# TensorE issues the score matmuls of the next unit before the last tasks of a slot, in two attention layers

### What does this kernel compute?

```python
def attention_0(x, adj):                 # 8 heads of 48, scale 48 ** -0.5, bias = adj
    q, k, v = (split_heads(x @ w + b) for w, b in ((wq, bq), (wk, bk), (wv, bv)))
    attn = softmax(einsum('bhqd,bhkd->bhqk', q, k) * scaling + adj[:, None], axis=-1)
    return einsum('bhij,bhjd->bhid', attn, v).merge_heads() @ wo + bo

def attention_1(x, adj):                 # 12 heads of 32, scale 384 ** -0.5, bias = adj + adj
    q, k, v = x @ Wq.T, x @ Wk.T, x @ Wv.T + bv      # split into heads
    scores = einsum('bqhd,bkhd->bhqk', q, k) * scale + (adj + adj)[:, None]
    scores = where(any(scores != 0, axis=-1, keepdims=True), scores, -inf)
    p = nan_to_num(softmax(scores, axis=-1))
    return einsum('bhqk,bkhd->bqhd', p, v).merge_heads() @ Wo.T + bo

def layer_0(x, adj):
    a = rmsnorm(x + attention_0(x, adj), alpha1, gamma1)
    return rmsnorm(a + silu(a @ w1 + b1) @ w2 + b2, alpha2, gamma2)   # feed-forward of 1536

# x (16, 512, 384), adj (16, 512, 512), both float32
x = layernorm(x + layer_0(x, adj))
x = layernorm(x + attention_1(x, adj))
```

### What was edited?

In every slot but the first of all, `score` of the slot's own unit is no longer called at its start. The score matmuls of the next unit (of the next batch's unit 0 in the last slot) are called in the slot before, after transposes 2 and 3 and before the last fillers. Nothing else changes: the work, the buffers, the semaphores and the programs of the other engines are as before.

```diff
@@ -737,7 +737,7 @@
                     b, n = (i, s - 1) if s else (i - 1, NU - 1)
                     old = s <= NU and not (first and s == 0)
                     fill = fillers(i, s)
-                    if s < NU:
+                    if first and s == 0:
                         score(i, s)
                     if not L.between:
                         weigh_slot(i, par, s)
@@ -752,6 +752,10 @@
                     if old:
                         transposed(b, n, 2)
                         transposed(b, n, 3)
+                    if s < NU - 1:
+                        score(i, s + 1)
+                    elif s == NU - 1 and not last:
+                        score(i + 1, 0)
                     for kind, of, idx in fill[mid:]:
                         task(kind, of, idx, claim(i, par, (kind, idx, s)))
```

### Where does the old version spend its time?

The page is one execution under the profiler, slowest core; times in us unless marked ns, Lnnn a source line. Parts: engine busy times, 40 slices in busy tenths (PEclk is TensorE's granted clock), DMA queues, the critical chain, the costliest instruction groups (busy, mean ns, idle before and its releaser), DMA issues. The chain is left out here.

```text
span 3714.8 us, 73689 instructions
## 1 busy us (share of the span) xinstructions
PE 3437.4 (93%) x22304; PEld 2576.3 (69%) x22304; DVE 2013.7 (54%) x5674; ACT 2169.8 (58%) x5133; POOL 1390.0 (37%) x1722
## 2 busy tenths in 40 slices
PE   7999999999999969999999996999898989889996
PEld 5776767676677658888888884666666666666664
DVE  3544545454455535555555554666565656556664
ACT  4565656565556634444444444777666767666775
POOL 2343333343333420101110112455555555555555
PEclk9999999999999979999999998999999999999998
DMA  2021111111111031111111112011111111111100
GB/s 96 13 75 39 38 39 38 38 47 65 40 38 38 18 118 43 51 63 64 51 59 59 68 43 96 13 38 48 38 55 38 39 39 42 39 47 39 38 18 27
DMA packets 103353, 175.74 MB, mean 47 GB/s; under 512 B 4288, under 2 KB 83392, under 8 KB 102976
## 3 DMA queue, kind: packets, MB, share of 16 engines
q1 hardware_dynamic: 102976, 171.21, 13.5%
HBM read 120.86 MB, written 37.75 MB: 43 GB/s over the span
## 5 line engine op out<-in xcount | busy, mean ns | idle before, releaser
L355 ACT ACTIVATE a_probs<-a_neg_s,a_neg_max 128x512 f32<-128x512 f32 x1280 | 914.0, 717 | 633.8 <-DVE a_neg_max L482 633.8
L482 DVE CUSTOM_DVE_ANT_0 a_neg_s<-a_sc,a_adj 128x512 f32<-128x512 f32 x1280 | 808.3, 686 | 264.2 <-PE a_sc L690 214.3
L701 PEld LDWEIGHTS a_tp<-a_ident,a_probs 128*128 128x128 f32 x5120 | 567.7, 143 | 428.8 <-issue 234.2
L701 PE MATMUL a_tp<-a_ident,a_probs 128*128 128x128 f32 x5120 | 741.8, 282 | 108.0 <-ACT a_pt L364 77.3
L269 POOL TENSOR_SCALAR a_probs<-a_probs,a_row_inv,a_row_keep 128x512 f32<-128x512 f32 x768 | 582.3, 768 | 641.6 <-DVE a_row_inv L495 641.6
L364 ACT ACTIVATE a_pt<-a_tp 128x512 f32<-128x512 f32 x960 | 561.3, 585 | 173.3 <-PE a_tp L701 173.1
L269 POOL TENSOR_SCALAR a_probs<-a_probs,a_row_inv 128x512 f32<-128x512 f32 x512 | 351.6, 702 | 775.9 <-DVE a_row_inv L495 775.8
L690 PE MATMUL a_sc<-a_k_t,a_q_t 32*128 32x512 f32 (+1 forms) x2560 | 484.8, 645 | 31.1 <-issue 30.5
L713 PE MATMUL a_rb<-a_pt,a_v 128*32 128x256 f32 (+1 forms) x5120 | 448.2, 393 | 2.4 <-ACT a_pt L364 1.5
L713 PEld LDWEIGHTS a_rb<-a_pt,a_v 128*32 128x32 f32 (+1 forms) x5120 | 230.4, 123 | 230.0 <-issue 127.0
L894 ACT ACTIVATE ff_tanh<-ff_ring,ff_b_half 128x512 f32<-128x512 f32 x192 | 132.2, 689 | 413.0 <-PE ff_ring L1039 413.0
(11 more groups left out here) (106 smaller groups left out, 5735.9 us busy)
## 6 DMA issues: line engine op xcount, KB each, us to landing
a_adj<-in_adj_dram SPq DMA_DIRECT2D x32, 1024.0 KB, 7.9
a_x_in<-in_x_dram SPq DMA_DIRECT2D x16, 768.0 KB, 6.1
a_y<-in_x_dram SPq DMA_DIRECT2D x16, 768.0 KB, 4.8
attended_dram<-a_y SPq DMA_DIRECT2D x16, 768.0 KB, 3.6
ff_a_in<-attended_dram SPq DMA_DIRECT2D x16, 768.0 KB, 4.5
ff_a_res<-ff_a_in SPq DMA_DIRECT2D x16, 768.0 KB, 3.5
ff_x_res<-in_x_dram SPq DMA_DIRECT2D x16, 768.0 KB, 4.5
layer_dram<-ff_y SPq DMA_DIRECT2D x16, 768.0 KB, 3.6
```

The source lines that it names most:

```text
L355: act.activation(probs[:, (4 * n + k) % PR], neg_s[:, (4 * n + k) % NR], ACT.Exp, scale=-1.0, bias=neg_max[:, n % 2, k:k + 1], accum_out=r ...
L482: dve.tensor_tensor_reduce(out=neg_s[:, (4 * n + k) % NR], in0=sc[:, k], in1=adj_sb[par][:, t], scale=-L.adj_factor, scalar=3.0e38, op0=AL ...
L701: last = pe.transpose(tp[:, k % 2, c * P:(c + 1) * P], probs[:, (4 * n + k) % PR, c * P:(c + 1) * P], ident[:])
```

### What were the times without the change?

| quantity | value |
|---|---|
| time, median of 3 runs | 3706.02 us (3703.58 to 3709.6) |
| profiled execution, its own time | 3716.6 us |
| span of the profile | 3714.8 us |
| mean granted TensorE clock | 0.975 |
| PE (TensorE matmul) busy | 3437.4 us, 93% |
| PEld (TensorE weight load) busy | 2576.3 us, 69% |
| DVE (VectorE) busy | 2013.7 us, 54% |
| ACT (ScalarE) busy | 2169.8 us, 58% |
| POOL (GpSimd) busy | 1390.0 us, 37% |

### Did it help?

The edit cost 2.6% of the run time.

The kernel with the change takes 3807.6 us (median of 4 runs) where the kernel before takes 3707.8 us on the same chip: 2.65% slower, ratio 1.0265 with a 95% interval of 1.0243 to 1.0287. The forecast was 3648 us and faster.

A forecast was written before the change was run, and what follows sets the result against it. TensorE was taken to bound both attention layers; shorter waits of 30 (copies), 10 (scaling), 12 (bank) and 6 us (first layer) sum to 58 us, so 3706 - 58 = 3648 us, range 3618 to 3690 us.

The forecast's parts named there:

- TensorE bounds both layers: Both attention layers: TensorE busy 1289.92 of 1350 us and 1297.86 of 1450 us, no other engine above 978.46 us.
- The copy waits of the second layer: Second attention layer: TensorE's transposes waiting for ScalarE's copies, expected to shrink by about 30 of 50.5 us.
- The wait of 15.0 us for the bank that `ct_l` is read from: Second layer: TensorE waiting for a bank of rb that VectorE had still to read, expected to shrink by 12 us.
- The scaling wait: Second layer: TensorE waiting for GpSimd's scaled rows, expected to shrink by 10 of 20.0 us.
- The strongest way to the other side: All 320 slots: scores before the filler delay its awaited result by a tenth of a microsecond; 3738 us, slower 0.06.

### Why was the prediction wrong?

The forecast was 58 us off the kernel before, to 3648 us; the kernel got 100 us slower (3807.6 us). In what follows a sum is VectorE's reading of a score tile (scores plus bias, with the row maximum), and a copy is ScalarE's reading of a transposed tile, which frees its bank for a later transpose.

**What was right.** TensorE bounds both layers, as forecast. (The 1350 us read for the first layer held only 1225 us of it; the rest was the feed-forward layer and the step to it. Within 100 to 1300 us TensorE was busy for 1177 us, so the reading stands.) The copy waits of the second layer before the change do lie behind VectorE's sums: with the scores and the sums both moved ahead of the late fillers they fell from 50.5 to 6.8 us.

**What came true by luck.** The wait of 15.0 us for the bank that `ct_l` is read from went away, as 12 of 15.0 us had been counted. The reason given was that VectorE would read the bank earlier. It read it later, its read starting 5.59 instead of 5.39 us after transpose 0 of that slot; but TensorE now makes 1.07 us of scores before the x tile that needs the bank, and comes for it that much later.

**The step that failed.** The forecast said that scores issued ahead of the last fillers are ready when VectorE has done its part of the filler, so that sums, exponentials and copies all move forward by about 0.9 us against TensorE's transposes. The first half holds: VectorE's wait for scores fell from 214.3 to 16.7 us. The second does not. The transposes moved too: before the change 1.07 us (second layer) or 1.9 us (first layer) of score matmuls stood between the filler and the next slot's work, and while TensorE made them VectorE and ScalarE read the filler. With the scores gone from there, TensorE reaches the transposes sooner after the filler, and VectorE, which in its own program still does the filler first, starts the sums later against them: from -2.38 to -1.20 us in slot 5 of the first layer, from +0.47 to +0.67 us in slot 2 of the second. The copy waits grew from 13.1 and 50.5 us to 38.9 and 94.6 us instead of falling by about 36. The trace before held this: the sums that waited 0.88 us for scores were compared with the scores, and never with the transposes whose copies they gate. Only in three of the twenty slots, with a filler of ScalarE's alone in front, did the sums come forward, as in slot 10 of the second layer (from +0.47 to -1.73 us), and that slot got 0.44 us shorter. The scaling wait, of which 10 of 20.0 us were to go, went to 16.2 us; it does not follow the sums alone, as it was 21.5 us with VectorE's sums moved ahead of the fillers and went only when ScalarE's first exponential was moved too.

The Trainium skill, page "TensorE: Matmul & The Clock Gate", section "Architectural detail: the array is 16× 32×32, not 1× 128×128", says that ScalarE and VectorE take their instructions strictly first in, first out. By that rule an early score is of no use to VectorE while an unfinished filler stands ahead of it, and the trace agrees: in one slot the scores ended at 431.25 us, VectorE was idle for the filler's last matmul for 2.26 us, and its first sum began at 435.64 us, behind the read of the filler and four operations of the normalization.

**The main cause of the measured outcome: the scores were moved in TensorE's program alone, and VectorE kept doing the late filler before the sums.** With VectorE's sums moved ahead of the filler as well, TensorE's order as in the change, the kernel took 3682.2 us, 125 us less than the changed kernel and 0.7% less than the kernel before (ratio 0.9931, 0.9914 to 0.9947). The copy waits fell to 4.8 and 6.8 us, and ScalarE's wait for sums from 683.8 to 210.0 us. So VectorE's order decides whether the new place of the scores is a loss or a gain. It is not all of the 100 us: that run also took back waits that the kernel before had, while the part that comes next stayed.

**A second part stayed with the new place of the scores.** The forecast said that the change adds no work, so it can only give back idle time. No work was added, but the same matmuls in another order do not take the same time. Take a first-layer slot whose late filler is a v tile. The start-to-start steps (hand-offs) from the last matmul of one block to the first of the next, with `weigh` for the products with v, were in the median:

```
before:  transpose 3 -> v  0.03   v -> scores  0.27   scores -> weigh  0.52    sum 0.82
after:   transpose 3 -> scores  0.20   scores -> v  0.52   v -> weigh  0.27    sum 0.99
```

Nothing waits in either row. In the second layer, where transposes follow, the sum goes from 0.82 to 0.90 us with an o, v, q or k filler, in seven slots of twelve, and by 0 to 0.04 us in the others. Worked out from these steps, 0.17 us in each of 128 slots make 22 us in the first layer, and about 0.65 us in each of 16 batches make 10 us in the second. In two slots of eight of the first layer, those with an x tile last, `weigh` now follows the filler directly and waits for a bank that VectorE has still to read; this is the new wait of 11.7 us. An ordinary batch of the first layer stays 2.52 us longer even with VectorE's order moved, 16 times 2.52 or 40 us, and these two things together explain most of it. The steps are read from the traces; no run priced a hand-off alone.

The Trainium skill, same page, section "The mechanism" of the part on packing small matmuls, says that a weight load overlaps matmuls in flight only when it targets another row group. The scores use 48 or 32 rows each and the blocks behind them 128, so the 0.52 us behind scores could come of that; but the trace does not bear the rule out as it stands, since in a k tile of 128 rows the next weight load began at 426.44 us, while the matmul before it ran from 426.43 to 426.82 us. The measurement decides, and the reason for the 0.52 us stays open.

**A third part comes at the turns of the loop.** In the first layer a batch with a turn was 5.4 to 8.2 us longer than an ordinary one before the change, and about 10 us longer with it, at five turns: about 20 us. At one of them, VectorE is idle for 5.87 us for nothing that the profile shows. At the turns it was so before the change too, 4.1 to 4.9 us at a time. With the scores already made TensorE has nothing left that covers it, stops twice (3.04 and 2.28 us), and then runs at the lower clock for a while: 48 us in the five batches with a turn, where it was 24 us before. With the scores of a batch's first unit put back to the batch's start, the first layer fell by 20 us and the kernel took 3793.2 us. In the second layer the turns became cheaper with the change (batches with a turn took 94.0 to 94.6 us before and 92.6 to 94.0 us after). TensorE's idle time at each turn fell there from between 3.6 and 4.3 us to between 2.4 and 3.0 us, and the time at the lower clock in these five batches from 51 to 27 us.

**The bill.** First layer +70 us (a kernel with the change in that layer alone was 71 us slower): about 40 that stay with the new place of the scores, 13 (16 batches of 0.82 us) that went when VectorE's sums were moved, 20 at the turns, less some us at the ends. Second layer +27 us: 31 over ten batches without a turn (3.0 us each from longer copy waits, less 1.0 each from the bank wait that is gone, and hand-offs and clock beside them), less 4 over the five with one. So about half of the 100 us, 40 and 10 us, is the price of the new place itself, and the other half is longer waits, for copies and at the turns, which went when VectorE's order was moved. Moving it gave back 125 us, more than that half, because the turns of the first layer and the copy waits of the second had cost something before the change as well.

**The strongest way to the other side** was that the score matmuls, now standing between transpose 3 and the filler, delay a result that VectorE or ScalarE awaits in program order before the next unit; at a tenth of a microsecond in each of 320 slots this made 3738 us. That is the mechanism that was at work at VectorE, but it was given a chance of 6% and about a third of the size. It had neither the hand-offs nor the turns. First-layer slots grew by 0.2 us even where nothing waits, and slots of either layer by up to 1.4 us where VectorE had more to do; three slots of the second layer shrank by 0.4 us or more.

### What carries over to other kernels?

In a kernel of hand-ordered engine programs, issuing work ahead pays only if all engines on the chain do it, and not one alone. Before an instruction is issued earlier, look at what its consumer does first in its own program: if that depends on work that now comes later, the consumer gains nothing, and the work that was moved no longer covers its latency. Measure an expected gain as the distance between the engine that waits and the one that gates it, here first sum against first transpose, and not as the idle time at the producer's end.

### What did the runs show of the hardware that was not expected?

- The order of matmul blocks has a price of its own: from the start of the last of the row-packed scores to any following block it takes 0.52 us, and from the last transpose 0.20 us to scores but 0.03 us to a v, o, q or k block. Putting scores between transposes and a filler, rather than between a filler and `weigh`, cost 0.17 us per slot.
- At a turn of a loop over two batches VectorE was idle 5.87 us for nothing that the profile shows. Where its work for the next unit was issued before the turn, the turn cost TensorE 0.5 us or less in the first layer (2.5 to 2.7 us in the second); where it wasn't, up to 10 us, with a fall of the granted clock to the lower level included.
- The granted clock is part of what waits cost. In the kernel where all three engines take the next unit ahead, a second-layer batch took 85.4 us at a mean granted clock of 0.98 and another with the same waits 83.7 us at 1.00.
